# Two-pass graph kernel: output stores by ScalarE, row sums split between VectorE (PSUM) and GpSimd, 84 native chunks in place of 164

## The chip, the cores and the metric

The kernel runs on one core of a Trainium2 chip. The metric is the device time of one execution in microseconds (us). Before the change it is 2457.42 us, the median of three runs (2453.17 to 2457.46). In the profile the engines are PE (TensorE, with PEld its weight loads), DVE (VectorE), ACT (ScalarE), POOL (GpSimd) and SP (SyncE, which only issues transfers here); a "q" behind a name is the engine's instruction queue.

## The reference

Two graph layers over one dense 10000 x 10000 adjacency matrix `adj` and 128 features:

```python
h = maximum(layernorm(x), 0)
x = x + relu(adj @ (item_feat @ W_item.T + b_item) + h @ W_user.T + b_user)
h = maximum(layernorm(x), 0)
d = power(adj.sum(axis=1), -0.5)          # 0 where infinite
x = x + ((d[:, None] * adj * d[None, :]) @ h) @ W.T + b
```

All is float32. The matrix is 400 MB and is needed in both layers, and the second layer needs the row sums of all of it (`d`) and the first layer's result.

## The kernel before

**Tiling.** `adj` is cut into 20 x 20 chunks: block `b` holds 512 rows of the result (272 in the last), chunk `k` 512 columns. The host stores each chunk transposed, as 128 partitions x 4 tiles x 512 (for k = 19 there are 3 tiles), 1 MB. A chunk is the moving operand of TensorE, the 128 x 128 tiles of features are the weights, and a block's sum over k stays in PSUM (`s_ps`).

**Two passes.** Pass 1 goes over all 400 chunks: `adj @ item_feat` for block b, and, where the second layer's features of a chunk k are known already (k < b and k < EARLY = 10), also that chunk's product for the second layer, into `part_ps`, which is stored to memory. Pass 2 loads the other 255 chunks again: 20 in its block 0, one fewer with each block, ten from block 10 on. A block is a "turn" (0 to 19, then 20 to 39), and the place of a chunk within its block is its position `pos`.

**Kinds of chunk.** TensorE's fp32 is made of two reduced (fp32r) parts. A *split* chunk is divided: ScalarE copies `raw` to `a_hi` (L283), VectorE subtracts to give `a_lo` (L415), two buffers of each, and TensorE runs three products per tile (L583, L585, L591). A *single* makes one sum, a *double* two (s_ps and part_ps, twice the products). A *native* chunk goes to TensorE as plain fp32 (L575), with one product per tile that shows as two records, and needs neither engine's split. `STAY_NATIVE` (L15) and `is_native` say which; `order_of` (L42) mixes the kinds within a block by a running balance `lead` of VectorE against TensorE. There are 164 native, 91 single and 145 double chunks in pass 1; pass 2 has only split singles.

**Row sums.** VectorE adds every chunk of pass 1 to `acc` (128 x 2048 in SBUF, L433; the first two in one add, L429), folds the four planes at the end of a block (L436, L440), and TensorE sums over partitions by a product with ones (L601).

**Queues.** Each engine runs its own list in order. SyncE issues the chunk loads (L234), into five slots of `raw`, each when the chunk five steps earlier is done with: TensorE's use for a native, `a_lo` for a split one, in pass 1 also VectorE's sum. In pass 2 it also issues the output store of the block before (L247), at position 8:

```python
if st.turn > NB and st.pos == 8:
    store_out(st.b - 1)
```

(`store_out` waits for `res_ready` and then issues the transfer.)

The result `res` is made by VectorE at position 6 (L526), from TensorE's product at position 3 (L628), from `s_t`, which VectorE makes at position 1 (L515). ScalarE reloads `x_in` and `part` (L364, L367) at position 7. The tail of a block of pass 1 (matrix products, layernorm of the result and of the next rows) is spread in the same way over the positions of the next block.

## Time and profile before

| | |
|---|---|
| Median of three runs | 2457.42 us |
| Profiled execution: time, span | 2455.93 us, 2454.1 us |
| TensorE, VectorE, ScalarE, GpSimd busy | 97%, 86%, 42%, 0% |
| Mean granted TensorE clock | 0.984 |
| DMA | 704.58 MB, mean 287 GB/s |
| Pass 1, then pass 2 | to about 1644 us, then to 2454 us |

The profile's page has busy times over the whole span; since the two passes differ, the windows by stage are to be read first. Matrix products overlap in their records, so the time of one is read from the distance of two starts, and a TensorE that is busy all the time has no gap, but need not be at its peak.

### The profile page before, as it was taken

What the parts mean: (1) busy time and instruction counts of PE and PEld (TensorE: products, weight loads), DVE (VectorE), ACT (ScalarE), POOL (GpSimd) and SP (SyncE); (2) the same over time, 40 slices, a digit from 0 to 9 for tenths busy, and PEclk for the clock granted to TensorE, in tenths of its full rate; (3) what the DMA queues carried; (4) which work ended last, traced back from release to release, by engine and by line L of the source; (5) the groups of instructions that cost most, each with busy time, mean ns of one, the idle gap of its engine ahead of it and who ended that gap; (6) DMA issues with size and microseconds to landing.
All of it is one profiled execution on the core that took longest, in us unless ns stands there. A gap on an engine that the chain in (4) does not pass through costs nothing.

```text
span 2454.1 us, 24607 instructions
## 1 busy us (share of the span) xinstructions
PE 2382.1 (97%) x9544; PEld 1723.1 (70%) x9544; DVE 2111.5 (86%) x1719; ACT 1038.8 (42%) x847; POOL 0.7 (0%) x7
## 2 busy tenths in 40 slices
PE   8999999999999999999999999999998999999998
PEld 4556666666777777777777777787777777767677
DVE  7999999999999989989988988988877777777776
ACT  2232333333334334323323333347665665655554
POOL 0000000000000000000000000000000000000000
PEclk9999999999999999999999999999999999989899
DMA  9878777776667666666667666679889988887886
GB/s 396 324 293 300 297 276 276 271 268 266 248 249 266 232 240 254 237 234 247 244 242 264 238 232 250 215 270 367 365 323 360 354 356 324 339 347 313 331 323 255
DMA packets 129029, 704.58 MB, mean 287 GB/s; under 512 B 13072, under 2 KB 29200, under 8 KB 53776
## 3 DMA queue, kind: packets, MB, share of 16 engines
q1 hardware_dynamic: 112640, 674.72, 71.5%
q10 hardware_dynamic: 16272, 28.29, 3.4%
q8 instruction: 75, 1.23, 0.2%
q14 instruction: 42, 0.34, 0.0%
HBM read 685.21 MB, written 17.74 MB: 286 GB/s over the span
## 4 chain that ended last, share of the span: by engine, by line
PE 85%; DMA 7%; DVE 4%; ACT 2%; issue 2%; SPq 0%; DVEq 0%; ACTq 0%
PE s_ps L575 21%; PE s_ps L583 16%; PE s_ps L591 15%; PE s_ps L585 15%; DMA raw<-adj 6%; PE part_ps L583 5%; PE part_ps L585 5%; PE part_ps L591 5%; ACT a_hi L283 2%; DVE a_lo L415 1%; DVE acc L433 1%; DVE res L526 1%; DMA feat_f<-items 1%; PE nat L628 1%; PE nat L610 1%
## 5 line engine op out<-in xcount | busy, mean ns | idle before, releaser
L415 DVE TENSOR_TENSOR a_lo<-raw,a_hi 128x2048 fp32r<-128x2048 f32 (+2 forms) x491 | 1078.5, 2198 | 301.5 <-ACT a_hi L283 298.1
L283 ACT ACTIVATE a_hi<-raw 128x2048 fp32r<-128x2048 f32 (+2 forms) x491 | 902.2, 1841 | 944.7 <-DMA raw<-adj 282.3
L583 PE MATMUL s_ps<-a_hi,feat 128*128 128x512 f32 (+2 forms) x1924 | 807.6, 421 | 50.9 <-ACT a_hi L283 50.6
L433 DVE TENSOR_TENSOR acc<-acc,raw 128x2048 f32<-128x2048 f32 (+1 forms) x360 | 794.7, 2208 | 11.4 <-DVE acc L433 0.5
L585 PE MATMUL s_ps<-a_hi,feat 128*128 128x512 f32 (+2 forms) x1924 | 752.2, 392 | 0.0
L575 PE MATMUL s_ps<-raw,feat_f 128*128 128x512 f32 (+1 forms) x1312 | 576.5, 587 | 6.1 <-DMA raw<-adj 6.1
L591 PE MATMUL s_ps<-a_lo,feat 128*128 128x512 f32 (+2 forms) x1924 | 532.7, 396 | 10.7 <-DVE a_lo L415 10.2
L583 PEld LDWEIGHTS s_ps<-a_hi,feat 128*128 128x128 f32 (+1 forms) x1924 | 368.7, 192 | 173.5 <-ACT a_hi L283 59.7
L591 PEld LDWEIGHTS s_ps<-a_lo,feat 128*128 128x128 f32 (+1 forms) x1924 | 357.2, 191 | 120.2 <-DVE a_lo L415 26.8
L575 PEld LDWEIGHTS s_ps<-raw,feat_f 128*128 128x128 f32 x1312 | 248.1, 190 | 263.4 <-issue 253.7
L585 PEld LDWEIGHTS s_ps<-a_hi,feat 128*128 128x128 f32 (+1 forms) x1924 | 369.4, 192 | 89.3 <-issue 23.4
L583 PE MATMUL part_ps<-a_hi,feat 128*128 128x512 f32 (+1 forms) x580 | 220.5, 382 | 0.0
L585 PE MATMUL part_ps<-a_hi,feat 128*128 128x512 f32 (+1 forms) x580 | 220.5, 382 | 0.0
L591 PE MATMUL part_ps<-a_lo,feat 128*128 128x512 f32 (+1 forms) x580 | 151.0, 382 | 0.0
L583 PEld LDWEIGHTS part_ps<-a_hi,feat 128*128 128x128 f32 x580 | 108.9, 188 | 21.2
L585 PEld LDWEIGHTS part_ps<-a_hi,feat 128*128 128x128 f32 x580 | 108.9, 188 | 21.1
L591 PEld LDWEIGHTS part_ps<-a_lo,feat 128*128 128x128 f32 x580 | 107.0, 188 | 21.1
L338 ACT ACTIVATE s_t<-s_ps 128x512 f32<-128x512 f32 (+1 forms) x20 | 11.7, 586 | 123.7 <-PE part_ps L591 117.1
L309 ACT ACTIVATE root<-rec 128x12 f32<-128x12 f32 (+2 forms) x21 | 4.5, 212 | 130.7 <-DVE rec L472 130.7
L318 ACT ACTIVATE feat_f<-x1d,shift,rs 128x128 f32<-128x128 f32 x44 | 18.2, 484 | 64.5 <-DVE shift L488 64.5
L429 DVE TENSOR_TENSOR acc<-raw 128x2048 f32<-128x2048 f32 (+1 forms) x20 | 44.7, 2234 | 0.1
L293 ACT ACTIVATE feat<-feat_f 128x512 fp32r<-128x512 f32 x34 | 20.9, 616 | 38.2 <-DMA feat_f<-items 38.2
(56 smaller groups left out, 572.2 us busy)
## 6 DMA issues: line engine op xcount, KB each, us to landing
raw<-adj SPq DMA_DIRECT2D x587, 1024.0 KB, 6.8
raw<-adj SPq DMA_DIRECT2D x38, 768.0 KB, 6.1
raw<-adj_last SPq DMA_DIRECT2D x28, 544.0 KB, 4.6
x_and_d<-x1d ACTq DMA_DIRECT2D x20, 258.0 KB, 5.0
x_in<-x_and_d ACTq DMA_DIRECT2D x20, 258.0 KB, 3.4
feat_f<-items SPq DMA_DIRECT2D x20, 256.0 KB, 9.7
x_in<-xs ACTq DMA_DIRECT2D x20, 256.0 KB, 2.9
out<-res SPq DMA_DIRECT2D x20, 256.0 KB, 3.2
```

The costliest lines, as they stand in the source:

```text
L283: nc.scalar.activation(a_hi[:, st.s % SPLIT][here], raw[:, st.slot][here], ACT.Copy).then_inc(a_hi_ready, 1)
L293: nc.scalar.activation(feat[:, c.hi], feat_f32[:, c.lo], ACT.Copy).then_inc(feat_hi_ready, 1)
L415: nc.vector.tensor_tensor(a_lo[:, st.s % SPLIT][here], raw[:, st.slot][here], a_hi[:, st.s % SPLIT][here].bitcast(f32), ALU.subtract).then ...
L429: nc.vector.tensor_tensor(acc[here], raw[:, first.slot][here], raw[:, st.slot][here], ALU.add).then_inc(summed, 2)
L433: nc.vector.tensor_tensor(acc[here], acc[here], raw[:, st.slot][here], ALU.add).then_inc(summed, 1)
L526: ins = nc.vector.scalar_tensor_tensor(res[:, c], nat[:, c * F:(c + 1) * F], x_in[:, C * F + c:C * F + c + 1], tmp[:, c], ALU.mult, ALU.add)
L575: last = nc.tensor.matmul(out_, feat_f32[0:rows, lo, t], raw[0:rows, st.slot, t, 0:n], start=opens and t == 0, stop=closes and t == st.til ...
L583: nc.tensor.matmul(out_, feat[0:rows, lo, t], high[0:rows, t, 0:n], start=opens and t == 0, stop=False)
L585: last = nc.tensor.matmul(out_, feat[0:rows, hi, t], high[0:rows, t, 0:n], start=False, stop=False)
L591: last = nc.tensor.matmul(out_, feat[0:rows, hi, t], low[0:rows, t, 0:n], start=False, stop=closes and t == st.tiles - 1)
L610: last = nc.tensor.matmul(nat[:, c * F:(c + 1) * F], h0_t[:, c * P:(c + 1) * P], wu_sb[:], start=False, stop=True)
L628: last = nc.tensor.matmul(nat[:, c * F:(c + 1) * F], s_t[:, c * P:(c + 1) * P], w_sb[:], start=True, stop=True)
```

## The change

The output store of pass 2 moves from SyncE's queue to ScalarE's, at the same position, and ScalarE's two reloads move from position 7 to 8. `acc` becomes three planes in PSUM, which VectorE adds; the fourth plane of each chunk with four tiles is added by GpSimd to `acc_plane` in SBUF, with a semaphore `plane_summed` on which the slot's reload and the fold wait too. The fold is three adds of 512 elements. To free PSUM banks `part_ps` has one buffer and `sums_ps` lies in `h0_ps`, with waits changed to suit. `STAY_NATIVE` goes from six entries to two, so pass 1 has 84 native, 171 single and 145 double chunks, in another order. In blocks 10 and later the order of kinds was N D S D N D S D N D N S D D N D S D N D (from block 11 on) and is N D S S D D S D D S N D S D D S D D S S. The last layer's weights and bias share the tiles of the first layer's and are loaded at position 12 of turn 20. `raw`, `a_hi` and `a_lo` are flat, so a chunk of fewer columns is contiguous, and `feat` is one tensor per slot.

```diff
 
-STAY_NATIVE = (11, 13, 14, 16, 17, 18)
...
             return len(rest) / whole if rest else -1.0
-        if singles and lead >= 0 and len(order) > 1:
+        if singles and (lead >= 0 and len(order) > 1 or not order and not natives):
             order.append(singles.pop(0))
-            lead -= 2.3
-        elif due(doubles, d) > due(natives, n):
+            lead -= 1.8
+        elif due(doubles, d) > due(natives, n) and order:
             order.append(doubles.pop(0))
-            lead += 0.5
+            lead += 0.9
         elif natives:
             order.append(natives.pop(0))
-            lead += 0.6
+            lead += 1.2
         elif doubles:
             order.append(doubles.pop(0))
-            lead += 0.5
...
 split_steps = []
+planes = 0
 for g, st in enumerate(STEPS):
     st.g = g
     st.slot, st.loads = g % RAW, g // RAW + 1
+    planes += st.tiles == C
+    st.planes = planes
     st.s = None
...
-    raw = sb("raw", [128, RAW, C, R])
-    a_hi = sb("a_hi", [128, SPLIT, C, R], f32r)
-    a_lo = sb("a_lo", [128, SPLIT, C, R], f32r)
-    acc = sb("acc", [128, C, R])
+    feat = [sb(f"feat{i}", [128, C, F], f32r) for i in range(SLOTS)]
+    feat_f32 = [nc.alloc_sbuf_tensor_at(f"feat_f32_{i}", [128, C, F], f32, offset=feat_at + i * C * F * 4)
+                for i in range(SLOTS)]
+    raw = sb("raw", [128, RAW, C * R])
+    a_hi = sb("a_hi", [128, SPLIT, C * R], f32r)
+    a_lo = sb("a_lo", [128, SPLIT, C * R], f32r)
+    acc_plane = sb("acc_plane", [128, R])
...
     s_ps = [ps("s_ps0"), ps("s_ps1")]
-    part_ps = [ps("part_ps0"), ps("part_ps1")]
-    nat, h0_ps, sums_ps = ps("nat"), ps("h0_ps"), ps("sums_ps")
+    part_ps, nat, h0_ps = ps("part_ps"), ps("nat"), ps("h0_ps")
+    sums_ps = h0_ps
+    acc = nc.alloc_psum_tensor("acc", [128, 3, R], f32)
...
                         sp.wait_ge(summed, old.g + 1)
+                        if old.tiles == C:
+                            sp.wait_ge(plane_summed, old.planes)
...
-                if st.turn > NB and st.pos == 8:
-                    store_out(st.b - 1)
-            store_out(NB - 1)
...
+            def sum_plane(st):
+
+                n = st.cols
+                if st.pos == 0 or st.tiles < C:
+                    return
+                fourth = slice(3 * n, 4 * n)
+                pool.wait_ge(raw_loaded[st.slot], 16 * st.loads)
+                if st.pos == 1:
+                    first = STEPS[st.g - 1]
+                    pool.wait_ge(raw_loaded[first.slot], 16 * first.loads)
+                    if st.b:
+                        pool.wait_ge(rows_summed, st.b)
+                    nc.gpsimd.tensor_tensor(acc_plane[:, 0:n], raw[:, first.slot, fourth], raw[:, st.slot, fourth],
+                                            ALU.add).then_inc(plane_summed, 2)
+                    return
+                pool.wait_ge(plane_summed, st.planes - 1)
+                nc.gpsimd.tensor_tensor(acc_plane[:, 0:n], acc_plane[:, 0:n], raw[:, st.slot, fourth],
+                                        ALU.add).then_inc(plane_summed, 1)
+
+            for st in STEPS:
+                if st.p == 1:
+                    sum_plane(st)
...
-                for dst, src in ((wi_sb, wi), (wu_sb, wu), (w_sb, w), (bi_sb, bi), (bu_sb, bu), (bl_sb, bl)):
+                for dst, src in ((wi_sb, wi), (wu_sb, wu), (bi_sb, bi), (bu_sb, bu)):
+                    act.dma_start(dst[:], src).then_inc(consts_loaded, 16)
+
+            def load_second_constants():
+                act.wait_ge(x_used, NB)
+                for dst, src in ((w_sb, w), (bl_sb, bl)):
                     act.dma_start(dst[:], src).then_inc(consts_loaded, 16)
...
+            def store_out(n):
+                act.wait_ge(res_ready, n + 1)
+                act.dma_start(out[n], res[:]).then_inc(out_stored, 16)
...
-                if st.p == 2 and st.pos == (st.length - 3 if st.b == 0 else 7):
+                if st.turn == NB and st.pos == 12:
+                    load_second_constants()
+                if st.turn > NB and st.pos == 8:
+                    store_out(st.b - 1)
+                if st.p == 2 and st.pos == (st.length - 3 if st.b == 0 else 8):
                     load_rows(st.b)
+            store_out(NB - 1)
...
+                n = st.cols
+                here = acc[:, :, 0:n]
+
+                def planes_of(o):
+                    return raw[:, o.slot, 0:3 * n].rearrange("p (t n) -> p t n", t=3)
...
-                    nc.vector.tensor_tensor(acc[here], raw[:, first.slot][here], raw[:, st.slot][here],
-                                            ALU.add).then_inc(summed, 2)
+                    nc.vector.tensor_tensor(here, planes_of(first), planes_of(st), ALU.add).then_inc(summed, 2)
                     return
                 dve.wait_ge(summed, st.g)
-                nc.vector.tensor_tensor(acc[here], acc[here], raw[:, st.slot][here], ALU.add).then_inc(summed, 1)
+                nc.vector.tensor_tensor(here, here, planes_of(st), ALU.add).then_inc(summed, 1)
                 if st.pos == NB - 1:
                     dve.wait_ge(summed, st.g + 1)
-                    nc.vector.tensor_tensor(acc[:, 0:2, 0:st.cols], acc[:, 0:2, 0:st.cols], acc[:, 2:4, 0:st.cols],
-                                            ALU.add).then_inc(folded, 1)
-                    dve.wait_ge(folded, st.b + 1)
+                    dve.wait_ge(plane_summed, st.planes)
                     dve.wait_ge(h0_turned, st.b + 1)
-                    nc.vector.tensor_tensor(total[:, 0:st.cols], acc[:, 0, 0:st.cols], acc[:, 1, 0:st.cols],
+                    nc.vector.tensor_tensor(total[:, 0:n], acc[:, 0, 0:n], acc_plane[:, 0:n], ALU.add).then_inc(folded, 1)
+                    dve.wait_ge(folded, 2 * st.b + 1)
+                    nc.vector.tensor_tensor(total[:, 0:n], acc[:, 1, 0:n], total[:, 0:n], ALU.add).then_inc(folded, 1)
+                    dve.wait_ge(folded, 2 * st.b + 2)
+                    nc.vector.tensor_tensor(total[:, 0:n], acc[:, 2, 0:n], total[:, 0:n],
                                             ALU.add).then_inc(rows_summed, 1)
...
-                    target = part_ps[bank] if st.p == 1 else s_ps[bank]
+                    target = part_ps if st.p == 1 else s_ps[bank]
                     made.append((target[:, 0:n], H2_LO[st.k], H2_HI[st.k], st is both[0], st is both[-1]))
+                    if st.p == 1 and st is both[0] and st.b >= 2:
+                        pe.wait_ge(part_saved, st.b - 1)
...
-                    if n:
-                        pe.wait_ge(nat_read, n)
+                    pe.wait_ge(h0_t_ready, n + 1)
...
                 if pos == 4:
                     pe.wait_ge(s_ready, n + 1)
-                    pe.wait_ge(h0_t_ready, n + 1)
+                    if n:
+                        pe.wait_ge(nat_read, n)
...
-                        pe.wait_ge(h0_t_ready, b)
+                        pe.wait_ge(nat_read, b)
...
-                    if 3 <= st.turn < NB:
-                        pe.wait_ge(part_saved, st.turn - 2)
```

## Rows read from the trace of the kernel before

**Rows 1.** The page: span, then busy time (share of the span) and instructions of each engine.
```profile
span 2454.1 us, 24607 instructions
PE 2382.1 (97%) x9544; PEld 1723.1 (70%) x9544; DVE 2111.5 (86%) x1719; ACT 1038.8 (42%) x847; POOL 0.7 (0%) x7
```

**Rows 2.** Windows by stage: length, busy us of each engine, TensorE clock, DMA share, GB/s.
```profile
0.00:84.89 84.89, 76.03 (x202) 38.26 (x203) 68.35 (x54) 20.51 (x21) 0.73 (x7) 1.00 0.95 378
...
882.74:1507.51 624.77, 624.77 (x2529) 457.60 (x2528) 564.18 (x469) 223.98 (x211) 0.00 (x0) 1.00 0.66 245
...
1704.00:2428.00 724.00, 676.39 (x2806) 529.16 (x2804) 545.99 (x334) 426.22 (x228) 0.00 (x0) 0.95 0.85 339
...
1640.00:1680.00 40.00, 38.29 (x191) 31.95 (x190) 34.36 (x42) 24.82 (x20) 0.00 (x0) 1.00 1.02 415
```

**Rows 3.** Waits of SyncE's queue, 1640 to 2454 us: total, times, longest.
```profile
SPq L234 <- DVE a_lo L415: 514.2, 194, 6.6
SPq L247 <- DVE res L526: 187.8, 20, 10.7
```

**Rows 4.** The chain that ended last, in order of time: start, us, what.
```profile
1311.39 3.43 PE s_ps L575 x8
...
2147.65 7.94 DMA raw<-adj
...
2417.89 5.76 DMA raw<-adj
...
2440.53 4.53 DMA raw<-adj_last
```

**Rows 5.** Windows of 4 us around one output store, columns as in rows 2.
```profile
2070.00:2074.00 4.00, 4.00 (x20) 3.30 (x19) 3.52 (x6) 2.36 (x2) 0.00 (x0) 1.00 0.02 4
...
2078.00:2082.00 4.00, 2.30 (x10) 1.42 (x8) 1.05 (x1) 0.67 (x1) 0.00 (x0) 1.00 1.01 399
2082.00:2086.00 4.00, 2.71 (x7) 2.14 (x8) 2.57 (x2) 3.15 (x2) 0.00 (x0) 0.69 1.02 422
```

**Rows 6.** Timeline of VectorE and ScalarE there: start, us, instruction, [idle before].
```profile
2072.69 1.12 DVE L526 SCALAR_TENSOR_TENSOR res<-nat,x_in,tmp 128x128 f32<-128x128 f32 x4
...
2074.81 1.92 ACT L283 ACTIVATE a_hi<-raw 128x2048 fp32r<-128x2048 f32 x1 [1.64 <-PE s_ps L585]
```

**Rows 7.** Timeline of TensorE: two block starts, one chunk of pass 2, the tail's product.
```profile
882.74 0.95 PE L601 MATMUL sums_ps<-ones,tmp 128*128 128x1 f32 x8
...
1507.51 0.95 PE L601 MATMUL sums_ps<-ones,tmp 128*128 128x1 f32 x8
...
1908.63 0.39 PE L583 MATMUL s_ps<-a_hi,feat 128*128 128x512 f32 x1
...
1911.35 0.39 PE L583 MATMUL s_ps<-a_hi,feat 128*128 128x512 f32 x1
...
2434.49 1.05 PE L628 MATMUL nat<-w_sb,s_t 128*128 128x128 f32 x8
```

**Rows 8.** Timeline of VectorE in blocks 0 and 1.
```profile
75.02 1.75 DVE L415 TENSOR_TENSOR a_lo<-raw,a_hi 128x1536 fp32r<-128x1536 f32 x1
76.69 1.75 DVE L433 TENSOR_TENSOR acc<-acc,raw 128x1536 f32<-128x1536 f32 x1
...
82.77 2.29 DVE L415 TENSOR_TENSOR a_lo<-raw,a_hi 128x2048 fp32r<-128x2048 f32 x1
84.97 2.29 DVE L433 TENSOR_TENSOR acc<-acc,raw 128x2048 f32<-128x2048 f32 x1
```

**Rows 9.** Groups by shape: count, busy us, mean ns of one, idle before.
```profile
L519 DVE TENSOR_TENSOR tmp<-x_in,bl_sb 128x512 f32<-128x512 f32 x20 | 13.7, 684 | 0.0
...
L515 DVE TENSOR_TENSOR s_t<-s_ps,part 128x512 f32<-128x512 f32 x18 | 12.3, 683 | 0.0
...
L269 POOL TENSOR_SCALAR_AFFINE_SELECT ident<-ident 128x128 f32<-128x128 f32 x1 | 0.3, 292 | 0.2 <-POOL ident L267 0.2
```

**Rows 10.** DMA issues, 1707 to 2428 us: count, KB each, median us to landing.
```profile
part<-part_of_second ACTq DMA_DIRECT2D x18, 256.0 KB, 7.7
```

More of the change, by code:

```diff
@@ L202, in gnn_kernel @@
     feat_hi_ready, feat_lo_ready = sem("feat_hi_ready"), sem("feat_lo_ready")
-    summed, folded, rows_summed = sem("summed"), sem("folded"), sem("rows_summed")
+    summed, plane_summed, folded, rows_summed = (sem(n) for n in ("summed", "plane_summed", "folded", "rows_summed"))
     s_ready, part_saved = sem("s_ready"), sem("part_saved")
@@ L214, in h2_target @@
     def h2_target(n):
-        return feat_f32[:, H2_LO[n]] if n < EARLY or n == NB - 1 else res
+        return feat_f32[H2_LO[n]] if n < EARLY or n == NB - 1 else res
     block = nc.Block()
@@ L242, in load_h2 @@
                 sp.wait_ge(chunk_used, step_at(1, NB - 1, OLD_ITEM[k]).g + 1)
[L243 to L247 removed]
+                sp.dma_start(feat_f32[H2_LO[k]][:], h2_dram[k]).then_inc(h2_loaded[k - EARLY], 16)
             for st in STEPS:
@@ L281, in split_chunk @@
                     act.wait_ge(a_lo_ready, st.s - SPLIT + 1)
-                here = (slice(0, P), slice(0, st.tiles), slice(0, st.cols))
-                nc.scalar.activation(a_hi[:, st.s % SPLIT][here], raw[:, st.slot][here], ACT.Copy).then_inc(
-                    a_hi_ready, 1)
+                nc.scalar.activation(a_hi[:, st.s % SPLIT, 0:st.width], raw[:, st.slot, 0:st.width],
+                                     ACT.Copy).then_inc(a_hi_ready, 1)
             def convert(c):
@@ L341, in tail1 @@
                             act.wait_ge(part_stored, 16 * (n - 1))
-                        nc.scalar.activation(part[:, 0:cols], part_ps[n % 2][:, 0:cols], ACT.Copy).then_inc(
+                        nc.scalar.activation(part[:, 0:cols], part_ps[:, 0:cols], ACT.Copy).then_inc(
                             part_saved, 1)
@@ L413, in split_chunk @@
                     dve.wait_ge(chunk_used, split_steps[st.s - SPLIT].g + 1)
-                here = (slice(0, P), slice(0, st.tiles), slice(0, st.cols))
-                nc.vector.tensor_tensor(a_lo[:, st.s % SPLIT][here], raw[:, st.slot][here],
-                                        a_hi[:, st.s % SPLIT][here].bitcast(f32), ALU.subtract).then_inc(a_lo_ready, 1)
+                nc.vector.tensor_tensor(a_lo[:, st.s % SPLIT, 0:st.width], raw[:, st.slot, 0:st.width],
+                                        a_hi[:, st.s % SPLIT, 0:st.width].bitcast(f32),
+                                        ALU.subtract).then_inc(a_lo_ready, 1)
             def sum_chunk(st):
-                here = (slice(0, P), slice(0, st.tiles), slice(0, st.cols))
+                n = st.cols
+                here = acc[:, :, 0:n]
+                def planes_of(o):
+                    return raw[:, o.slot, 0:3 * n].rearrange("p (t n) -> p t n", t=3)
                 if st.pos == 0:
@@ L574, in multiply @@
                         for t, rows in enumerate(st.rows):
-                            last = nc.tensor.matmul(out_, feat_f32[0:rows, lo, t], raw[0:rows, st.slot, t, 0:n],
+                            last = nc.tensor.matmul(out_, feat_f32[lo][0:rows, t], raw[0:rows, st.slot, t * n:t * n + n],
                                                     start=opens and t == 0, stop=closes and t == st.tiles - 1)
@@ L582, in multiply @@
                     for t, rows in enumerate(st.rows):
-                        nc.tensor.matmul(out_, feat[0:rows, lo, t], high[0:rows, t, 0:n],
+                        nc.tensor.matmul(out_, feat[lo][0:rows, t], high[0:rows, t * n:t * n + n],
                                          start=opens and t == 0, stop=False)
-                        last = nc.tensor.matmul(out_, feat[0:rows, hi, t], high[0:rows, t, 0:n],
+                        last = nc.tensor.matmul(out_, feat[hi][0:rows, t], high[0:rows, t * n:t * n + n],
                                                 start=False, stop=False)
@@ L590, in multiply @@
                     for t, rows in enumerate(st.rows):
-                        last = nc.tensor.matmul(out_, feat[0:rows, hi, t], low[0:rows, t, 0:n],
+                        last = nc.tensor.matmul(out_, feat[hi][0:rows, t], low[0:rows, t * n:t * n + n],
                                                 start=False, stop=closes and t == st.tiles - 1)
@@ L674, in blocks @@
         out[:N] = a[lo:hi].T
-        return np.ascontiguousarray(out.reshape(NB, C, P, hi - lo).transpose(0, 2, 1, 3))
+        return np.ascontiguousarray(out.reshape(NB, C, P, hi - lo).transpose(0, 2, 1, 3)).reshape(NB, P, -1)
     arrays = {
```

33 lines of the change are left out of this document (17 added, 16 removed).

## The prediction

> **What bounds the kernel now.** I read the page's head first [rows 1]: TensorE is busy 97% of a span of 2454.1 us and VectorE 86%. Averages hide that there are two stages, so the windows come next [rows 2]. Over seven whole blocks of pass 1 (882.74 to 1507.51 us) TensorE is busy all 624.77 us at clock 1.00, VectorE 564.18 us, DMA share 0.66: pass 1 is bound by TensorE, with VectorE 10% behind it. Over blocks 1 to 18 of pass 2 (1704 to 2428 us) TensorE is busy 676 of 724 us at clock 0.95, VectorE 546, and the DMA share is 0.85 at 339 GB/s: here nothing is full, so something waits. The queue waits of SyncE name it [rows 3]: 187.8 us in 20 waits at L247, the output store, for `res` of L526. The chain of waits [rows 4] has native chunks on TensorE all through pass 1 and, once per block of pass 2, "DMA raw<-adj" of 6 to 8 us. Fine windows around one of these places [rows 5] show the mechanism: DMA falls to 4 GB/s while SyncE stands at the store (9.4 us each time, 187.8 / 20), and some 8 us later TensorE is starved (2.30 and 2.71 of 4 us busy) and comes back at a granted clock of 0.69 (part of that window at the 1.2 GHz level). SyncE issues loads five chunks ahead of their use, so at position 8 it asks for a result that VectorE makes at position 6, about three chunks later; five slots of `raw` run empty meanwhile.
>
> **Part 1, the output store by ScalarE.** ScalarE reaches position 8 after its own copy of chunk 8. In [rows 6] `res` is ready at 2073.81 (2072.69 + 1.12), the copy of chunk 7 starts at 2074.81, and that of chunk 8 a chunk later: `res` is there about 3 us before ScalarE asks. So the wait costs ScalarE nothing, and SyncE is free. What it adds to ScalarE's queue is one issue of about 0.4 us beside the two that move with it from position 7 to 8. ScalarE's copy (1.92) and VectorE's subtraction (2.29) take 4.2 us of the 5.44 us (two chunks) that two buffers give, so 1.2 us of slack covers 0.4 us.
>
> What is late next? TensorE: a chunk of pass 2 takes 1911.35 - 1908.63 = 2.72 us [rows 7]. DMA: a block of ten chunks moves 9 x 1024 + 768 + 258 + 256 + 256 = 10754 KB = 11.0 MB; at 415 GB/s, which the windows hold for 40 us [rows 2], that is 26.5 us, against 27.2 + 1.05 (product of the tail, [rows 7]) = 28.3 us of TensorE. So TensorE takes over, with DMA at 94%. Working: blocks 1 to 18 have 135 + 90 = 225 chunks; 225 x 2.72 + 18 x 1.05 = 631 us; they take 724 us now [rows 2], so 93 us are lost there, and about 4 in the last block, whose chain has a stall of its own [rows 4]. The return of the clock to 1.00 is inside the 93, since 2.72 is a full-clock row. I leave 0.2 us per block as rest: **pass 2 gives 93 us**. Bounds: 97 if no stall is left; 25 if DMA can't follow (rival D). The load of `part` is issued one chunk later: it takes 7.7 us to land [rows 10] under the burst that follows each stall, and is wanted by VectorE at position 1 of the next block, three chunks later, 8.2 us plus its own 2.3. That fits, and the burst goes; if it didn't, VectorE would hold TensorE some 2 us a block, 36 us in all.
>
> **Part 2, 80 native chunks become split ones.** By the order code each block of pass 1 has four fewer (14 to 10 in block 0, 6 to 2 from block 9 on). A native chunk holds TensorE 3.43 us [rows 4], a split one with one product 2.72, so 0.71 x 4 = 2.84 us a block while TensorE is the bound: a block goes from 89.25 us ((1507.51 - 882.74) / 7, [rows 7]) to 86.4. Blocks 1 to 18: 51 us. Block 0 is DMA at share 0.95 [rows 2] and gains 0 to 3, the last block is 272 columns wide: 2 us for both.
>
> Is VectorE able to follow? Its busy time is 564.18 / 7 = 80.6 us per block now. Four more subtractions, each 84.97 - 82.77 = 2.20 us start to start: +8.8. Eighteen sums shrink from 2048 to 1536 elements, 2.20 to 76.69 - 75.02 = 1.67 [rows 8]: -9.5. The final fold goes from an add of 1024 elements and one of 512 to three of 512, 0.69 each [rows 9]; the 1024-element add lies between 0.69 and 1.67, so the change between -0.3 and +0.7: I take +0.2. Sum 80.1 of 86.4 us, 93%. Its order changes too (S S D D in place of N D S D): a single split chunk costs it 3.87 against TensorE's 2.72, two in a row put it 2.3 us back, a double chunk (5.44 against 3.87) returns 1.6; the two split buffers hold about that much.
>
> **Part 3, three planes in PSUM.** No VectorE write to PSUM is in the trace. A read costs nothing: the add with `s_ps` as input takes 683 ns, the one from SBUF 684 [rows 9]. I take 1.67 us for the PSUM sum, with ends: nothing (or a gain as small as the 1 ns between those rows), or as much as the 2048-element sum of today, 2.20, which puts VectorE at 89.6 us a block and undoes part 2.
>
> **Part 4, GpSimd's plane.** 360 adds (18 a block) of 512 elements beside everything else. The only GpSimd rows are tiny: 292 ns for 128 elements [rows 9]. For 512 that gives between 0.29 (all fixed) and 1.17 us (all by element); with two inputs up to 2.3. I take 1.2. At 18 x 1.2 = 22 us a block GpSimd itself is never late (at 2.3, 41 us), and it is ahead of VectorE, since it waits for the load alone; only at position 1 it waits for the fold. What it may cost is VectorE's time, by contention, which no row shows: from nothing to the whole 1.2 us for each add. I take 0.16 us an add, since an add that begins at a random moment meets the beginning of a subtraction about one time in four, and then for half its length; 3 us a block. VectorE is then at 83 of 86.4 us, 96%, and I charge pass 1 with 0.8 us a block that leaks to TensorE, 14 us. **Pass 1 gives 51 + 2 - 14 = 39 us.**
> The Trainium skill (SBUF — State Buffer, "Who interferes with whom") says that a VectorE instruction with two SBUF inputs and a GpSimd instruction that reads SBUF exclude each other for a whole instruction, and that one with at most one SBUF input does not contend. By it the sums into PSUM run beside GpSimd and only the subtractions collide; no row of before can show it, and the sum above stands without it.
>
> The other waits: `part_ps` has one buffer, so TensorE waits at the first double chunk (position 1) for ScalarE's two copies of 512 elements, less together than the 1.92 us of 2048 [rows 6] after the last product; the native chunk of 3.43 us at position 0 hides it. From block 1 to 18 SyncE has GpSimd as one more releaser of slots, ahead of VectorE. Both at nothing.
>
> **Sum.** 93 + 39 = 132 us off the profiled execution's 2455.9 us (span 2454.1): 2324 us; off the median of 2457.4: 2325 us.
>
> **Rivals.**
> B, VectorE becomes the bound of pass 1: contention near 0.5 us an add, or a slower PSUM sum, 80.1 + 9.5 = 89.6 us a block, as long as today. For it: 93% before any contention. Against: two of three of its new terms are bounded by rows. Pass 1 gives nothing: 2457 - 93 = 2364.
> C, slower than before: each plane add holds VectorE for its whole 1.2 us, and with waits 1.3. Then 80.1 + 18 x 1.3 = 103.5 us a block, 14.2 more than today in 18 blocks, +256, less 93: 2620. It decides from (89.25 + 93 / 18 - 80.1) / 18 = 0.80 us an add. For it: every chunk has a subtraction or a sum under way. Against: it needs every add to hit.
> D, DMA bounds pass 2: the 339 GB/s of that window are the rate that lasts and 415 only a burst. A block is then 11.0 / 0.339 = 32.4 us against 33.8 now (2417.89 - 2147.65 over 8, [rows 4]): 1.4 x 18 = 25 in place of 93: 2457 - 39 - 25 = 2393. Against: the mean contains the holes of [rows 5], and 415 lasted 40 us.
> The Trainium skill (SBUF — State Buffer, "Summary: rules for kernel authors") would have about 358 GB/s from HBM: an estimate of 30.7 us a block and a gain near 56 us in pass 2. The windows of this trace are above it for 40 us on end.
> E, the store does not do what it is for: ScalarE waits for `res` as SyncE did and its copies come late: 2457 - 39 = 2418. The 3 us of [rows 6] speak against it.
>
> **How the numbers follow.** Forecast 0.63 (2300 to 2345 its own range), B 0.12, D 0.12, E 0.04, C 0.06, no change 0.03 (losses of B and D together). The range takes in B and most of D: 2296 to 2394; below it only a gain larger than all stalls and chunks together would lie, above it C and E. A change under 0.2% (5 us) is about what can't be told from none. Faster 0.92, within 0.2% 0.02, slower 0.06.
>
> **What would show it.** Right: no wait at the output store in SyncE's queue; pass 2 blocks of ten chunks at 28 to 29 us, clock 1.00, no "DMA raw<-adj" per block in the chain; pass 1 blocks at 86.4 to 87.5 us; sums at 1.7 us in VectorE's rows; plane adds near 1.2 us. Wrong: TensorE waiting in pass 1 for `a_lo` (B, C), subtractions longer than 2.29 us or late behind GpSimd (C), DMA share at 1.0 all through pass 2 (D), ScalarE waiting for L526 (E).

## The result and the profile after

The changed kernel takes 2389.13 us in the median of 4 runs (2386.48 to 2397.86), against 2456.68 us for the kernel before on the same chip. The ratio is 0.9734, with a 95% interval from 0.9706 to 0.9761. It is faster by 68 us, where the prediction had 132. The profiled execution took 2387.43 us, its span is 2384.9 us at a mean clock of 0.998.

The page's head of the changed kernel, columns as in [rows 1]:

```profile
span 2384.9 us, 26353 instructions
...
PE 2306.2 (97%) x9864; PEld 1758.5 (74%) x9864; DVE 2206.7 (93%) x1823; ACT 1192.0 (50%) x931; POOL 747.9 (31%) x367
```

The shares of the chain of waits by engine:

```profile
PE 68%; DVE 16%; issue 10%; ACT 3%; DMA 2%; ACTq 0%; SPq 0%; DVEq 0%
```

VectorE has 95 us more of busy time than in [rows 1], where part 2 was to add none and part 4 some 57 (3 us in each of 19 blocks), and it holds 16% of the chain. The windows by stage (columns as in [rows 2]) show where. The cuts lie at the product that ends the row sums of a block (`sums_ps`, L648; L601 in the kernel before), here those of block 10, of block 18 and of block 19; both kernels issue it behind the second chunk of the next block. I call its start the block's sum. The last line is 17 blocks of ten or more chunks of pass 2.

```profile
0.00:917.66 917.66, 859.17 (x3319) 599.50 (x3320) 873.98 (x766) 371.64 (x353) 398.93 (x208) 0.99 0.74 270
917.66:1612.15 694.49, 691.15 (x3017) 544.32 (x3016) 672.42 (x578) 317.12 (x273) 331.07 (x145) 1.00 0.69 247
1612.15:1668.15 56.00, 51.55 (x371) 48.32 (x370) 51.35 (x72) 28.35 (x36) 17.90 (x16) 1.00 0.75 259
1668.15:2384.90 716.75, 704.36 (x3161) 566.32 (x3159) 608.95 (x410) 474.91 (x272) 0.00 (x0) 1.00 0.97 377
1738.26:2344.93 606.67, 604.06 (x2667) 485.35 (x2666) 518.46 (x318) 405.43 (x216) 0.00 (x0) 1.00 0.99 387
```

In the kernel before the same points lie at 882.74 us (block 10, [rows 7]) and 1649.01 us (block 19), and 805.1 us follow. So pass 2 is 88.3 us shorter (805.09 - 716.75), and pass 1 is **19.1 us longer** (1668.15 - 1649.01), where the prediction had it 39 us shorter. By block 10 it is 34.9 us behind (917.66 - 882.74); from there to block 19 it wins back 15.8.

Up to block 10 TensorE now waits for both parts of a split chunk (waits of PE, 0 to 917 us: total, times, longest), where all of pass 1 of the kernel before has 4.6 us of the first and 1.8 us of the second:

```profile
PE s_ps L639 <- DVE a_lo L452: 38.6, 38, 2.1
PE s_ps L631 <- ACT a_hi L307: 13.2, 6, 3.3
```

SyncE's queue in pass 2, 1668 to 2385 us, is rid of the wait at L247 in [rows 3]; what stays is the wait for free slots, and one at the very end:

```profile
SPq L244 <- DVE a_lo L452: 614.5, 248, 5.7
SPq L263 <- DMA out<-res: 14.9, 1, 14.9
```

The groups by shape between 917.66 and 1529.47 us (seven late blocks of pass 1), columns as in [rows 9], show what GpSimd's adds do:

```profile
L452 DVE TENSOR_TENSOR a_lo<-raw,a_hi 128x2048 fp32r<-128x2048 f32 x120 | 300.9, 2508 | 12.9 <-ACT a_hi L307 12.7
L290 POOL TENSOR_TENSOR acc_plane<-acc_plane,raw 128x512 f32<-128x512 f32 x120 | 271.7, 2264 | 184.1 <-DMA raw<-adj 177.8 <-POOL acc_plane L290 0.4
L475 DVE TENSOR_TENSOR acc<-acc,raw 128x1536 f32<-128x1536 f32 x127 | 223.1, 1757 | 0.7
L472 DVE TENSOR_TENSOR acc<-raw 128x1536 f32<-128x1536 f32 x7 | 19.9, 2836 | 0.0
L452 DVE TENSOR_TENSOR a_lo<-raw,a_hi 128x1536 fp32r<-128x1536 f32 x7 | 12.3, 1752 | 1.6 <-PE part_ps L639 1.6
```

The sum into PSUM takes 1757 ns, within 2 ns of the 1536-element instructions of [rows 8]: part 3 was right. The first sum of a block, whose two inputs both lie in SBUF, takes 2836. The subtraction takes 2508 ns in the mean and not 2.29 us, and a plane add 2264. The timelines of VectorE and then GpSimd say why (start, us, instruction, [idle before]):

```profile
1305.13 3.36 DVE L452 TENSOR_TENSOR a_lo<-raw,a_hi 128x2048 fp32r<-128x2048 f32 x1
1308.41 1.75 DVE L475 TENSOR_TENSOR acc<-acc,raw 128x1536 f32<-128x1536 f32 x1
1310.08 2.27 DVE L452 TENSOR_TENSOR a_lo<-raw,a_hi 128x2048 fp32r<-128x2048 f32 x1
...
1305.05 1.29 POOL L290 TENSOR_TENSOR acc_plane<-acc_plane,raw 128x512 f32<-128x512 f32 x1 [2.46 <-DMA raw<-adj]
1310.25 3.26 POOL L290 TENSOR_TENSOR acc_plane<-acc_plane,raw 128x512 f32<-128x512 f32 x1 [3.91 <-DMA raw<-adj]
```

The add of 1305.05 started 0.08 us ahead of the subtraction: the add takes 1.29 us, the subtraction 3.36, which is 1.1 us more than 2.27. The add of 1310.25 started 0.17 us behind one: the subtraction keeps its 2.27, and the add takes 3.26. In both, the one that begins first keeps its time, and the other ends as late as if it had begun only then. The sums into PSUM are untouched. The start of a block is worst, since GpSimd has waited 21 us for the fold there and then catches up (VectorE, then GpSimd):

```profile
1348.68 2.83 DVE L472 TENSOR_TENSOR acc<-raw 128x1536 f32<-128x1536 f32 x1
1351.43 3.37 DVE L452 TENSOR_TENSOR a_lo<-raw,a_hi 128x2048 fp32r<-128x2048 f32 x1
1354.73 1.75 DVE L475 TENSOR_TENSOR acc<-acc,raw 128x1536 f32<-128x1536 f32 x1
1356.39 3.12 DVE L452 TENSOR_TENSOR a_lo<-raw,a_hi 128x2048 fp32r<-128x2048 f32 x1
...
1346.73 3.16 POOL L286 TENSOR_TENSOR acc_plane<-raw 128x512 f32<-128x512 f32 x1 [21.10 <-DVE tmp L484]
1350.04 12.07 POOL L290 TENSOR_TENSOR acc_plane<-acc_plane,raw 128x512 f32<-128x512 f32 x5
```

### The profile page after: what moved, and what is told of

The parts are those of the page before. It is cut to its first block, busy times and chain, and to the rows that moved or that the text cites. A ratio compares the mean times of both kernels' runs of the same rounds, so it can differ in the third digit from the quotient of the medians.

```text
span 2384.9 us, 26353 instructions
## 1 busy us (share of the span) xinstructions
PE 2306.2 (97%) x9864; PEld 1758.5 (74%) x9864; DVE 2206.7 (93%) x1823; ACT 1192.0 (50%) x931; POOL 747.9 (31%) x367
## 4 chain that ended last, share of the span: by engine, by line
PE 68%; DVE 16%; issue 10%; ACT 3%; DMA 2%; ACTq 0%; SPq 0%; DVEq 0%
PE s_ps L639 17%; PE s_ps L631 16%; PE s_ps L633 16%; DVE acc L475 8%; PE s_ps L623 5%; PE part_ps L631 4%; PE part_ps L633 4%; PE part_ps L639 4%; DVE a_lo L452 4%; ACT a_hi L307 2%; DVE feat L445 1%; DMA raw<-adj 1%; DMA feat_f<-items 1%; PE nat L678 1%; ACT tmp L354 1%
## 5 line engine op out<-in xcount | busy, mean ns | idle before, releaser
L307 ACT ACTIVATE a_hi<-raw 128x2048 fp32r<-128x2048 f32 (+3 forms) x571 | 1054.1, 1848 | 860.3 <-PE s_ps L633 336.3
L452 DVE TENSOR_TENSOR a_lo<-raw,a_hi 128x2048 fp32r<-128x2048 f32 (+3 forms) x571 | 1318.2, 2312 | 140.5 <-ACT a_hi L307 136.5
L631 PE MATMUL s_ps<-a_hi,feat 128*128 128x512 f32 (+1 forms) x2244 | 902.3, 403 | 18.0 <-ACT a_hi L307 17.7
L290 POOL TENSOR_TENSOR acc_plane<-acc_plane,raw 128x512 f32<-128x512 f32 (+1 forms) x340 | 687.6, 2022 | 582.5 <-DMA raw<-adj 544.6
L633 PE MATMUL s_ps<-a_hi,feat 128*128 128x512 f32 (+1 forms) x2244 | 862.3, 386 | 0.0
L639 PE MATMUL s_ps<-a_lo,feat 128*128 128x512 f32 (+1 forms) x2244 | 611.5, 392 | 50.0 <-DVE a_lo L452 49.3
L475 DVE TENSOR_TENSOR acc<-acc,raw 128x1536 f32<-128x1536 f32 (+1 forms) x360 | 619.2, 1720 | 5.5 <-DVE acc L475 0.5
L639 PEld LDWEIGHTS s_ps<-a_lo,feat 128*128 128x128 f32 x2244 | 408.7, 188 | 177.8 <-DVE a_lo L452 77.9
L631 PEld LDWEIGHTS s_ps<-a_hi,feat 128*128 128x128 f32 x2244 | 422.2, 188 | 140.2 <-issue 36.3
L633 PEld LDWEIGHTS s_ps<-a_hi,feat 128*128 128x128 f32 x2244 | 422.7, 188 | 91.4 <-issue 14.1
L623 PE MATMUL s_ps<-raw,feat_f 128*128 128x512 f32 (+1 forms) x672 | 301.5, 594 | 6.3 <-DMA raw<-adj 6.3
L623 PEld LDWEIGHTS s_ps<-raw,feat_f 128*128 128x128 f32 x672 | 127.5, 192 | 138.9 <-issue 133.7
L445 DVE TENSOR_TENSOR feat<-feat_f,feat 128x512 fp32r<-128x512 f32 x38 | 43.9, 1154 | 11.3 <-ACT feat L317 11.2
```

The source lines that it names most:

```text
L290: nc.gpsimd.tensor_tensor(acc_plane[:, 0:n], acc_plane[:, 0:n], raw[:, st.slot, fourth], ALU.add).then_inc(plane_summed, 1)
L307: nc.scalar.activation(a_hi[:, st.s % SPLIT, 0:st.width], raw[:, st.slot, 0:st.width], ACT.Copy).then_inc(a_hi_ready, 1)
L445: nc.vector.tensor_tensor(feat[c.lo][:], feat_f32[c.lo][:], feat[c.hi][:].bitcast(f32), ALU.subtract).then_inc(feat_lo_ready, 1)
L452: nc.vector.tensor_tensor(a_lo[:, st.s % SPLIT, 0:st.width], raw[:, st.slot, 0:st.width], a_hi[:, st.s % SPLIT, 0:st.width].bitcast(f32), ...
L475: nc.vector.tensor_tensor(here, here, planes_of(st), ALU.add).then_inc(summed, 1)
L623: last = nc.tensor.matmul(out_, feat_f32[lo][0:rows, t], raw[0:rows, st.slot, t * n:t * n + n], start=opens and t == 0, stop=closes and t ...
```

## Experiments

Theory T1 after this reading: pass 1 lost its gain to the exclusion between GpSimd's adds and VectorE; the store's part is sound. Rival T2: the new order of chunks, or the single `part_ps`, costs the gain, whatever GpSimd does. Ratios are to the kernel before on the same chip. It takes 2442 to 2445 us in these batches and took 2457 on the chip of the result above, so medians of different batches are not to be subtracted to the last few us. The time behind block 19's sum varies by some us between runs of one kernel (717.8 and 725.3 in two profiles of the gated kernel below), while that sum itself repeats to 0.2 us (1621.85 and 1621.69). So edits of pass 1 are compared by their block sums too.

**e1_store_only and e2_store_back.** The store edit alone on the kernel before, and the changed kernel without it. The edit of the first (the second is its reverse, reloads back at 7):

```diff
@@ SyncE
...
-                if st.turn > NB and st.pos == 8:
-                    store_out(st.b - 1)
-            store_out(NB - 1)
...
@@ ScalarE
...
-                if st.p == 2 and st.pos == (st.length - 3 if st.b == 0 else 7):
+                if st.turn > NB and st.pos == 8:
+                    store_out(st.b - 1)
+                if st.p == 2 and st.pos == (st.length - 3 if st.b == 0 else 8):
                     load_rows(st.b)
+            store_out(NB - 1)
```

> The kernel before with one edit: the output store and the two reloads as in the change (ScalarE, position 8). If pass 2 owes its whole gain to the store, pass 1 stays as before (block sums of block 18 near 1593 us) and pass 2 loses the 88 us that the two traces differ by: 2368 us, less than the changed kernel's 2389. If part of pass 2's gain came from the flat tiles or another part, 2375 us or more.

> The changed kernel with the store back in SyncE's queue and the reloads at position 7. If pass 1 of the change costs 19 us by itself, as the two traces say, this is slower than the kernel before: 2456 + 19 = 2475 us, and the chain has a raw load once per block of pass 2 again. If the parts interact, it comes out below 2456.

Measured: 2366.94 us, ratio 0.9694 [0.9649, 0.9739], for the store alone, and 2469.05 us, ratio 1.0106 [1.0030, 1.0183], for all the rest without it (2 runs). The store alone is faster than the whole change (2367 against 2389 us, though the two intervals of the ratio touch), and the rest alone makes the kernel 1.1% slower. The block sums say where each acts: e1 reaches block 19's sum at 1650.94 us (1649.01 in the kernel before), e2 at 1667.39 (1668.15 in the changed one), so neither moves pass 1. Behind it, by the profiled runs, the store is worth 92 us beside the old pass 1 (805.1 to 713.0) and 90 beside the new one (806.9 to 716.7): within these traces the two halves add up. Against the median of the kernel before on its own chip e1 gains only 75 us, where the runs of the kernel before lie between 2431 and 2459 us. With the store back on SyncE the old wait is back in its queue:

```profile
SPq L244 <- DVE a_lo L452: 512.2, 192, 7.1
SPq L256 <- DVE res L572: 188.7, 20, 11.1
```

**e3_no_plane.** The changed kernel without GpSimd's adds; the fourth plane is left out of the row sums.

```diff
-                        if old.tiles == C:
-                            sp.wait_ge(plane_summed, old.planes)
...
-            for st in STEPS:
-                if st.p == 1:
-                    sum_plane(st)
+            nc.gpsimd.memset(acc_plane[:], 0.0).then_inc(plane_summed, 1)
...
-                    dve.wait_ge(plane_summed, st.planes)
+                    dve.wait_ge(plane_summed, 1)
```

> The changed kernel without GpSimd's 360 plane adds (the fourth plane is left out of the row sums; a tile of zeros is folded in). Theory 1, pass 1 is bound by VectorE, which the adds hold up by 5 to 8 us a block: subtractions are all 2.29 us, the sum of the first two chunks 1.75 in place of 2.83, VectorE busy 80 us a late block; pass 1 shortens by 40 to 50 us, 2340 to 2350 us. Theory 2, the new order (runs of split chunks on two buffers, ScalarE's copies behind its waits) is what holds pass 1: VectorE gets idle time instead, and the time falls by under 15 us, 2375 or more.

Measured: 2337.56 us (2335.75 to 2346.67), ratio 0.9579 [0.9524, 0.9633]. T1 holds and T2 falls as the main cause: block 19's sum comes 46.9 us earlier (1668.15 to 1621.23). A late block takes 86.8 us. The edit also takes out the waits for the adds at the slots' reload and at the fold; e4 and e7b below keep them and gain as much, so it was not these. But blocks 3 to 9, with no add anywhere, take 561.4 us (225.53 to 786.93) against 563.7 before (229.84 to 793.53), where part 2 had 2.84 less for each, 20 in all. A second loss sits there.

**e4_gated.** The adds stay; each waits until VectorE has ended the subtraction of its chunk (or, at a native chunk, the sum before), so that it starts as VectorE begins a sum into PSUM.

```diff
                         pool.wait_ge(rows_summed, st.b)
+                    if not st.native:
+                        pool.wait_ge(a_lo_ready, st.s + 1)
...
                     return
+                if st.native:
+                    pool.wait_ge(summed, st.g)
+                else:
+                    pool.wait_ge(a_lo_ready, st.s + 1)
```

> The changed kernel with one more wait ahead of each plane add: for a split chunk until its subtraction is done, for a native one until the sum before it is done, so that the add of 1.27 us starts with VectorE's 1.67 us sum into PSUM and not during a subtraction. Theory 1: nearly all of what e3_no_plane gains, less one collision a block at the first two chunks, 2345 to 2360 us, with the plane adds at 1.3 us each. Theory 2: no change, 2385 or more.

Measured: 2343.02 us (2338.36 to 2352.49), ratio 0.9595 [0.9547, 0.9643]; run again as e8 it gave 2348.67 (0.9608). The same work, in the same order, with a wait more, is over 40 us faster (46 by block 19's sum, 1668.15 to 1621.85). In its seven late blocks (875.78 to 1483.26 us, e8) the add has 1294 ns, the subtraction 2350 and the first sum of a block 1759:

```profile
L458 DVE TENSOR_TENSOR a_lo<-raw,a_hi 128x2048 fp32r<-128x2048 f32 x119 | 279.7, 2350 | 33.1 <-ACT a_hi L313 32.3
L296 POOL TENSOR_TENSOR acc_plane<-acc_plane,raw 128x512 f32<-128x512 f32 x119 | 153.9, 1294 | 373.7 <-DVE a_lo L458 371.0 <-DVE acc L481 2.7
L478 DVE TENSOR_TENSOR acc<-raw 128x1536 f32<-128x1536 f32 x7 | 12.3, 1759 | 0.0
```

**e7b_write_only.** GpSimd stays busy in the changed kernel's places, but only writes: two fills of the plane in place of an add, a semaphore between them; the fourth plane is left out of the row sums.

```diff
+            def fill_first(n):
+                nc.gpsimd.memset(acc_plane[:, 0:n], 0.0).then_inc(plane_filled, 1)
+                fills.append(n)
+                pool.wait_ge(plane_filled, len(fills))
...
-                nc.gpsimd.tensor_tensor(acc_plane[:, 0:n], acc_plane[:, 0:n], raw[:, st.slot, fourth],
-                                        ALU.add).then_inc(plane_summed, 1)
+                fill_first(n)
+                nc.gpsimd.memset(acc_plane[:, 0:n], 0.0).then_inc(plane_summed, 1)
```

> The changed kernel in which each of GpSimd's adds to the fourth plane is replaced by two fills of that plane with zeros (GpSimd writes SBUF about as long as before, and reads nothing); the fourth plane is left out of the row sums, as in e3_no_plane. Theory R: only GpSimd's reads of SBUF hold VectorE's two-input operations; subtractions of 2048 columns then take 2.29 us, late blocks 86.8 us and the time is e3_no_plane's 2338 us (2333 to 2345). Theory W: any work of GpSimd on SBUF holds them; subtractions stay at 2.4 to 2.5 us on average, late blocks at 87.5 to 88 us and the time is 2365 to 2390 us.

Measured: 2335.89 us (2 runs), ratio 0.9567 [0.9500, 0.9634]: theory R, and the time of e3. The groups between 882 and 1529 us:

```profile
L460 DVE TENSOR_TENSOR a_lo<-raw,a_hi 128x2048 fp32r<-128x2048 f32 x127 | 290.3, 2286 | 43.6 <-ACT a_hi L315 43.4
L278 POOL MEMSET acc_plane<- 128x512 f32 x135 | 71.1, 527 | 497.1 <-DMA raw<-adj 354.7 <-DVE tmp L492 140.2
L299 POOL MEMSET acc_plane<- 128x512 f32 x128 | 67.5, 527 | 7.4
```

Writes of 1.05 us a chunk (2 x 527 ns) leave the subtraction at 2286 ns. So being busy and writing SBUF is not what shuts VectorE out; the adds, which read it, do. (A fill is also another kind of instruction than an add; an add that reads nothing from SBUF was not tried.)

**e6_old_natives.** The changed kernel with the 164 native chunks and the planner's costs of before.

```diff
-STAY_NATIVE = (13, 17)
+STAY_NATIVE = (11, 13, 14, 16, 17, 18)
...
-            lead -= 1.8
+            lead -= 2.3
...
```

> The changed kernel with the 164 native chunks of the kernel before (and its planner's costs): the accumulators in PSUM, the plane on GpSimd and the output store by ScalarE stay. Theory T1: late blocks are bound by TensorE at 89.25 us and VectorE has 8 to 9 us of room in each, which takes in the 5 to 7 us of contention that the adds cost, so pass 1 is as before and the time is that of the store alone, 2367 us (2362 to 2375). Rival: contention strikes at the wrong moments whatever room there is, late blocks then take over 90 us and the time is over 2385 us.

Measured: 2367.40 us (2364.43 to 2371.67), ratio 0.9688 [0.9661, 0.9716], that of e1 (0.9694). T1 holds: with VectorE relieved and TensorE's work as before, the adds cost nothing, for there is room (block 19's sum at 1648.69, 1649.01 in the kernel before). The single `part_ps` is in this kernel too, so that half of T2 is out. One block, columns as in [rows 2]:

```profile
1060.64:1149.86 89.22, 89.22 (x363) 65.44 (x361) 76.64 (x68) 32.10 (x31) 31.12 (x19) 1.00 0.65 245
```

**e5_tail_later, with e4 again as e8.** What is the second loss? In e8's block 7 ScalarE stands at position 13, before it copies the next chunk, until VectorE has the factors of the norm (`shift`). ScalarE, then VectorE:

```profile
569.49 1.92 ACT L313 ACTIVATE a_hi<-raw 128x2048 fp32r<-128x2048 f32 x1 [0.62 <-PE part_ps L639]
579.22 0.49 ACT L353 ACTIVATE feat_f<-x1d,shift,rs 128x128 f32<-128x128 f32 x1 [7.81 <-DVE shift L538]
...
582.32 1.89 ACT L313 ACTIVATE a_hi<-raw 128x2048 fp32r<-128x2048 f32 x1
...
579.10 1.76 DVE L481 TENSOR_TENSOR acc<-acc,raw 128x1536 f32<-128x1536 f32 x1
584.24 2.29 DVE L458 TENSOR_TENSOR a_lo<-raw,a_hi 128x2048 fp32r<-128x2048 f32 x1 [3.38 <-ACT a_hi L313]
```

ScalarE waits 7.81 us, does 3.1 us of the norm, and copies only then; VectorE, which has 3 us to spare in such a block, is idle for 3.38. Theory T-b: this is the second loss. The edit puts that work (L353, L385 and its store) one position later, on top of the gate:

```diff
-                if pos == 13:
+                if pos == 14:
...
-                if pos == 14:
+                if pos == 15:
...
-                if pos == 15 and EARLY <= n < NB - 1:
+                if pos == 16 and EARLY <= n < NB - 1:
```

> e4_gated with ScalarE's tail work of an output block (the norms, the scaling and the h2 store) one chunk position later in the next block's pass. Theory T-b: the missing gain of the early blocks is ScalarE waiting 7.8 us at position 13 for the norm, then copying late, so that VectorE and TensorE run dry; moved one position later the wait is gone, blocks 3 to 9 give back 10 to 17 us in all and the time is 2326 to 2335 us. Theory T-a: the wait is slack that the early blocks would lose elsewhere (VectorE is 94% busy there already), and the time is e4_gated's, 2343 us give or take 3.

> e4_gated once more, on the chip of e5_tail_later, so that the two stand side by side: 2343 us (2336 to 2350) by every theory. e5_tail_later's difference to it is what decides on the tail work.

Measured: **2323.46 us** (2319.03 to 2338.39, 6 runs), ratio 0.9514 [0.9483, 0.9545], against 2348.67 us (2339.41 to 2356.80), ratio 0.9608 [0.9582, 0.9635], for e8 on the same chip. T-b holds, and a little beyond its range. Block 19's sum comes 20.9 us earlier (1621.69 to 1600.78), 15.8 of them by block 10; the rest lies in late blocks, 0.4 us each, and in the last. ScalarE gets one more chunk copied ahead of its wait, which is 2.37 us long there:

```profile
565.54 1.92 ACT L313 ACTIVATE a_hi<-raw 128x2048 fp32r<-128x2048 f32 x1 [3.52 <-PE part_ps L639]
569.83 0.49 ACT L353 ACTIVATE feat_f<-x1d,shift,rs 128x128 f32<-128x128 f32 x1 [2.37 <-DVE shift L538]
```

A window from block sum to block sum (one early, one late block), and the shares of the chain of waits:

```profile
447.22:524.88 77.66, 77.66 (x318) 57.16 (x317) 76.73 (x72) 35.16 (x34) 25.58 (x19) 1.00 0.76 280
...
1119.16:1205.55 86.39, 86.39 (x379) 68.38 (x377) 80.81 (x73) 39.94 (x35) 24.64 (x18) 1.00 0.71 253
```

```profile
PE 89%; DVE 5%; DMA 3%; issue 2%; ACT 1%; SPq 0%; ACTq 0%; DVEq 0%
```

TensorE is busy without a gap in both. The early one took 80.54 us in the kernel before, so it gains the 2.84 us of part 2. This version is 5% faster than the kernel before and 2 to 3% faster than the changed one.

**e9_tail_only and e10_no_plane_tail.** The other two corners: the same edit of ScalarE on the changed kernel with its free adds, and on e3_no_plane with none (fourth plane left out of the row sums).

> The changed kernel with ScalarE's tail work one position later, and GpSimd's adds free to run when they like (no wait ahead of them, unlike e5_tail_later). In e5_tail_later against e8_gated_again this edit brought 24 us of span, all in blocks 3 to 10. Theory S (two separate losses that add up): the same 20 to 25 us come off here, 2364 to 2369 us. Theory O (one hides the other: with free adds VectorE is late anyway, so ScalarE's wait costs nothing): at most 5 us come off, 2384 to 2389 us.

> e3_no_plane (no adds on GpSimd at all, the fourth plane is left out of the row sums) with ScalarE's tail work one position later. Early blocks then run at TensorE's own pace (69.7, 71.7, 73.7 us and so on, 2.84 us below the kernel before), late blocks at 86.4 us: 2337.6 less 15 to 20, that is 2316 to 2323 us. What e5_tail_later's 2323.5 us lies above this is the contention that is left once the adds wait for a subtraction's end: 0 to 7 us. Should e3_no_plane's early blocks have another cause than ScalarE's wait, the time stays at 2337 us.

Measured: 2355.49 us, ratio 0.9647 [0.9602, 0.9692], and 2321.04 us, ratio 0.9502 [0.9450, 0.9553]. For e9 theory S is right, though the time lies 9 us below its range; by ratio the edit brings 21 us (0.9734 to 0.9647), by span 28, by block 19's sum 30.0, against 21.5 where there are no adds (e3 to e10). e10 is inside its range. Theory O is out, but the two losses do not simply add up: together they cost 8.5 us more. In e9 the late blocks take no harm from the free adds, the early ones do:

```profile
462.79:545.04 82.25, 79.09 (x318) 56.77 (x317) 81.39 (x72) 35.07 (x34) 34.06 (x19) 1.00 0.73 262
...
1155.57:1241.98 86.41, 86.41 (x379) 68.37 (x377) 83.39 (x73) 39.92 (x35) 42.14 (x19) 1.00 0.70 253
```

All the kernels by the sum of block 10 and of block 19, us from the span's start:

| kernel | adds | norm work of ScalarE | block 10 | block 19 |
|---|---|---|---|---|
| before | none | position 13 | 882.74 | 1649.01 |
| changed | free | 13 | 917.66 | 1668.15 |
| e9 | free | 14 | 896.38 | 1638.15 |
| e8 | gated | 13 | 875.78 | 1621.69 |
| e7b | writes only | 13 | 871.32 | 1617.33 |
| e3 | none | 13 | 873.74 | 1621.23 |
| e5 | gated | 14 | 859.95 | 1600.78 |
| e10 | none | 14 | 858.87 | 1599.70 |

## Why the prediction was right and wrong

**Pass 2 (part 1): right.** 88.3 us measured, 93 forecast. Blocks of ten chunks come every 28.27 us (six of them from 2175.33 to 2344.93; forecast 28.3), the clock is 1.00, SyncE no longer waits for `res`, and e1 gives the whole gain, so rival E is out. The DMA goes at 387 GB/s for 607 us, where rival D had 339, so D is out as well. Its sign was a bad one, though: the DMA share is 0.99, close to the 1.0 that was to show it, and yet TensorE is busy 604.06 of 606.67 us, and SyncE stands waiting for a free slot most of the time (614.5 of the 717 us of pass 2).

The 5 us missing come from a window. The prediction took 1704 to 2428 us for blocks 1 to 18; in the trace of before they begin 4 us later and last 720.0 us, not 724, so 89 us were lost there and not 93:

```profile
1708.11 0.50 PE L583 MATMUL s_ps<-a_hi,feat 128*128 128x512 f32 x1
...
2428.09 0.39 PE L583 MATMUL s_ps<-a_hi,feat 128*128 128x272 f32 x1
```

In the changed kernel the same blocks take 634.9 us (1727.24 to 2362.18), 4.0 above the 631 of TensorE; the forecast had 18 x 0.2 = 3.6 for that. It is not 0.2 in each: 3.7 us lie in two blocks (2084.07 to 2147.03), in which chunks and the reload of `part` landed late (VectorE waited 4.1 us for `part` in two waits, ScalarE 5.4 us for chunks in five). The last block gave 3.3 us of the 4.

**TensorE's gain in pass 1 (part 2): right in size.** e10, with both losses taken away, has block 19's sum 49.3 us earlier than before (1649.01 - 1599.70), late blocks of 86.4 us and VectorE at 79.7 us in them. The forecast was 51 + 2, 86.4 and 80.1. Part 3 was right too. So were the two waits set at nothing: TensorE shows no wait for ScalarE's save of `part_ps`, and SyncE waited 10.8 us in all for GpSimd, without TensorE waiting for a load after the first.

**What failed is the cover**, the term of 0.8 us a block that was to leak to TensorE, 14 us in all. From e10 to the changed kernel it is 68.5 us (1668.15 - 1599.70), so that pass 1 loses 19.1 us in place of gaining 39. The 68.5 come apart like this.

- *Contention (part 4), 38.5 us* (e9 less e10, 1638.15 - 1599.70), 37.5 of them by block 10. The add itself was sized well, 1.2 against 1.29 us. The 0.16 us an add were low: VectorE is busy 84.7 us a late block (593.00 over the seven from 917.66 to 1529.47 us) in place of 79.7, 5.0 us or 0.28 an add. The argument was that an add begins at random and mostly meets nothing. In fact 18 of 20 chunks of a late block have a subtraction, and at a block's start an add of the first two chunks and five more stand in line, and each gets in between two instructions of VectorE. Yet in late blocks that error did little: VectorE has 86.4 - 79.7 = 6.7 us of room, and e9's late blocks take 86.4 us. The forecast's leak of 0.8 us a block was, there, even too high. (The changed kernel's own late blocks take 87.4 us, 611.81 / 7; with no adds, e3, they take 86.8.)
- *The step that failed is the use of one balance for all blocks.* Part 2 worked VectorE's 80.1 of 86.4 us out of blocks 11 to 17 and let it stand for blocks 1 to 18. This window of the kernel before, not read then, has the balance of an early block (block 7; columns as in [rows 2]):

```profile
539.87:622.39 82.52, 82.52 (x318) 57.20 (x317) 77.57 (x68) 29.53 (x31) 0.00 (x0) 1.00 0.68 262
```

  VectorE is 94% busy here against 90% in the late blocks, as an early block has fewer double chunks for the same sums. With 2.84 us off the block, e10 has 76.40 of 79.69 us: 3.3 us of room, not 6.7. In the changed kernel VectorE is busy 84.70 us in this block (562.59 to 652.08 us): 8.3 us of contention into 3.3 us of room. The block takes 89.49; in e9, without the wait of the next point, it takes 86.49, with VectorE busy 85.07 of them.
- *ScalarE's wait for the norm, 21.5 us* (e3 less e10, 1621.23 - 1599.70), 14.9 of them by block 10. The prediction has no such term. The wait itself is old: in the kernel before ScalarE waits 50.7 us for `shift` in its 8 early blocks from 226 to 880 us, and TensorE shows no idle time there (82.52 of 82.52 above). In e3, with four native chunks fewer a block, another order and no adds, the wait costs time; so the change took what covered it. Whether it was the missing natives or their order was not tried apart. The prediction names what hides the new wait for `part_ps`, and did not ask the same of the waits that were already there.
- The two together cost 8.5 us more than one by one (68.5 - 38.5 - 21.5). Where these come from was not read block by block.
- *Idle time and clock.* Blocks 3 to 9 take 594.4 us in the changed kernel and 547.1 in e10. Of these 47 us, 36 are time in which TensorE is idle and 11 are longer busy time (555.97 against 544.94 us). A part of that is the granted clock, which falls behind pauses: in e3 TensorE is busy 3.50 and 3.43 us of the two stretches of 4 us from 590 to 598 us, and from 598 to 602 the clock is 0.61, so partly at the 1.2 GHz level. The prediction counted the clock in pass 2 only.

49.3 less 68.5 (-19.1 before rounding) is pass 1, and with 88.3 it gives the 69.2 us by which the span shrank. The measured 2389 us lies inside the stated 2296 to 2394 us by luck: the range was made wide for B and D, and what came was neither.

**The rivals.** B came nearest in mechanism (VectorE the bound of pass 1), but it holds only up to block 10, and there the loss goes beyond no gain: it had 2364. The chance for no change rests on a slip: the losses of B and D together leave 25 us, which is 2432 us and lies in neither that row nor the range. C's price was right for a hit, 1.1 us against 1.3, and wrong for the mean, 0.28 to 0.46 us an add (8.3 / 18) against the 0.80 at which it decides. On the exclusion the Trainium skill (SBUF — State Buffer, "Who interferes with whom") was the better guide than my guess from random starts: it has the two shut each other out for a whole instruction, sums into PSUM go free, and only GpSimd's reads count. The traces agree in all three, with 3.36 and 3.26 us for the one that comes second, 1757 ns for the sums, and 2286 ns beside fills.

**Left open.** Why an add costs VectorE more in an early block (0.46 us) than in a late one (0.28) was not tried. Fewer native chunks still, for the 5.6 us that VectorE has to spare in e5's late blocks (86.39 - 80.81), was not tried: the features of one more split chunk need a further tile in SBUF, for which its layout would have to change.

## What to carry to other kernels

A gain worked out for the bound engine is only as large as the room of the next one in each kind of block: read the second engine's share by block, early and late, and not from the stretch where the sum is easiest. When work is taken off the bound engine, old waits on the others lose their cover; list those that are there before, with what hides each. And work given to GpSimd that reads SBUF should wait for an instruction of VectorE that it doesn't collide with, here a sum into PSUM: one wait ahead of each add was worth over 40 us.

## What the runs showed of the hardware

- A subtraction of VectorE with two inputs in SBUF and an add of GpSimd that reads SBUF exclude each other in full, in either direction (3.36 in place of 2.27 us, 3.26 in place of 1.29), while sums of VectorE with one input and the output in PSUM keep 1757 to 1759 ns. Small instructions are caught too: the feature subtraction of 512 elements has 1154 ns in the mean of the changed kernel and 686 without adds. One input in SBUF is not always safe: L534 of e8, a scalar operation of 12 elements with both its one input and its output in SBUF, which has 173 ns without adds, shows 1.15 us beside an add:

```profile
577.43 1.15 DVE L534 TENSOR_SCALAR newt<-newt 128x12 f32<-128x12 f32 x1
...
577.26 1.29 POOL L296 TENSOR_TENSOR acc_plane<-acc_plane,raw 128x512 f32<-128x512 f32 x1 [0.39 <-DVE acc L481]
```

- The exclusion is not shown as idle time: the held instruction looks longer and counts as busy. The mark of it is a mean above the shortest of the same shape, on both engines (2508 against 2286 ns, 2264 against 1294).
- GpSimd adds 512 fp32 elements from SBUF in 1.29 us and fills them in 0.53.
- VectorE pays the same for a sum into PSUM as into SBUF (1757 ns for 1536 elements, 1.75 us in [rows 8]).
- One core moved 387 GB/s over 607 us at a DMA share of 0.99.
